# Position tables as the stationary operand, and row and column terms added inside the score banks

**Profile.** One profiled execution on the slowest core, in us unless ns is written; L12 is line 12 of the kernel. 1 busy time (PEld: TensorE's weight loads), 2 busy tenths in 40 slices (PEclk: granted clock), 3 DMA queues, 4 the chain that ended last, 5 costly groups with the idle time before them and its releaser, 6 DMA issues.

```text
span 1236.1 us, 19275 instructions
## 1 busy us (share of the span) xinstructions
PE 1198.9 (97%) x6640; PEld 970.9 (79%) x6640; DVE 697.4 (56%) x1434; ACT 475.7 (38%) x1229; POOL 641.8 (52%) x726
## 2 busy tenths in 40 slices
PE   6999999999999999999999999999998999999998
PEld 4788896478888888888878878788787878777887
DVE  7534443775665433765552577867337787458312
ACT  3611241035655410755540154545105545343312
POOL 4633389346556566656556645555564655463000
PEclk9999999999999999999999989999998999999999
DMA  5211114025666753576665357868535677720012
GB/s 186 84 44 51 35 52 122 8 65 178 189 187 180 208 167 95 151 206 178 198 181 158 96 157 211 237 197 242 174 103 161 176 209 229 208 97 1 34 35 68
DMA packets 159136, 171.81 MB, mean 139 GB/s; under 512 B 30656, under 2 KB 110176, under 8 KB 159040
## 3 DMA queue, kind: packets, MB, share of 16 engines
q1 hardware_dynamic: 148736, 163.70, 45.2%
q10 hardware_dynamic: 10304, 6.88, 1.8%
HBM read 120.20 MB, written 46.14 MB: 135 GB/s over the span
## 4 chain that ended last, share of the span: by engine, by line
PE 80%; DVE 9%; issue 4%; ACT 3%; DMA 3%; POOL 1%; SPq 1%; ACTq 0%; DVEq 0%; POOLq 0%
PE PS L1138 47%; PE PS L1786 7%; PE PS L682 7%; PE PS L962 3%; PE PS L1182 3%; PE PS L971 2%; PE PS L977 2%; PE PS L1214 2%; PE PS L1803 2%; PE PS L665 1%; PE PS L1203 1%; PE PS L1234 1%; DVE PS L1470 1%; DVE part L1530 1%; DVE bst L257 1%
## 5 line engine op out<-in xcount | busy, mean ns | idle before, releaser
L1138 PE MATMUL PS<-XB,w_hi 128*128 128x512 f32 x1024 | 334.6, 396 | 1.8 <-POOL w_lo L228 1.2
L226 POOL CAST w_hi<-w_raw 128x512 fp32r<-128x512 f32 x195 | 124.6, 639 | 298.6 <-PE PS L1138 214.8
L228 POOL TENSOR_TENSOR w_lo<-w_raw,w_hi 128x512 fp32r<-128x512 f32 x195 | 256.8, 1317 | 15.6
L1138 PEld LDWEIGHTS PS<-XB,w_hi 128*128 128x128 f32 x1024 | 194.0, 190 | 45.7 <-issue 3.2
L1353 ACT ACTIVATE part<-PS,nmax 128x256 f32<-128x256 f32 (+1 forms) x256 | 112.4, 444 | 290.7 <-DVE nmax L1473 182.4
L1138 PE MATMUL PS<-XB,w_lo 128*128 128x512 f32 x512 | 201.1, 393 | 0.0
L1138 PE MATMUL PS<-XB,part 128*128 128x512 f32 x768 | 189.0, 395 | 0.6 <-ACT part L1387 0.6
L1138 PEld LDWEIGHTS PS<-XB,part 128*128 128x128 f32 x768 | 145.5, 191 | 31.5 <-issue 1.0
L1484 DVE STREAM_TRANSPOSE part<-part 128x384 f32<-128x384 f32 (+1 forms) x128 | 82.1, 641 | 70.2 <-ACT part L1363 68.5
L1363 ACT ACTIVATE part<-part,prec 128x256 f32<-128x256 f32 (+1 forms) x256 | 105.9, 474 | 35.3 <-DVE prec L1488 27.2
L228 POOL TENSOR_TENSOR part<-part,part 128x512 fp32r<-128x512 f32 x85 | 111.2, 1309 | 6.8
(11 more groups left out here) (135 smaller groups left out, 1800.7 us busy)
## 6 DMA issues: line engine op xcount, KB each, us to landing
w_raw<-in_w SPq DMA_DIRECT2D x187, 256.0 KB, 2.8
part<-in_w SPq DMA_DIRECT2D x85, 256.0 KB, 3.0
part<-turned SPq DMA_DIRECT2D x32, 512.0 KB, 5.5
turned<-part SPq DMA_DIRECT2D x60, 256.0 KB, 4.4
turned<-part SPq DMA_DIRECT2D x64, 192.0 KB, 3.4
part<-turned SPq DMA_DIRECT2D x32, 384.0 KB, 4.4
values<-part SPq DMA_DIRECT2D x128, 64.0 KB, 2.3
part<-values SPq DMA_DIRECT2D x32, 256.0 KB, 4.7
```

The lines of the kernel that those rows point to most:

```text
L226: pool.tensor_copy(hi, raw).then_inc(w_hi_done, 1)
L228: pool.tensor_tensor(lo, raw, hi.bitcast(F32), ALU.subtract).then_inc(w_ready, 1)
L1138: m = nc.tensor.matmul(PS[:, bank, :], wt[:, (c % 4) * P:(c % 4) * P + P], rhs(hl, c), start=c == k == 0, stop=c == CK - 1 and k == 2)
```

**Starting point.**

- time, median of 3: 1235.68 us (1235.05 to 1236.21)
- profiled execution, its own time: 1237.92 us
- span of its trace: 1236.1 us
- PE (TensorE matmul) busy: 1198.9 us, 97%
- DVE (VectorE) busy: 697.4 us, 56%
- POOL (GpSimd) busy: 641.8 us, 52%
- ACT (ScalarE) busy: 475.7 us, 38%
- share of the span in the chain that ended last: PE 80%, DVE 9%, issue 4%, ACT 3%, DMA 3%
- DMA queue q1: 148736 packets, 163.70 MB, 45.2% of 16 engines
- DMA queue q10: 10304 packets, 6.88 MB, 1.8% of 16 engines

**Reference program.**

```python
def _gn(v, G=32, eps=1e-5):
    ...
    return ((g - m) / jnp.sqrt(s + eps)).reshape(v.shape)

def _L2_conv_ref(hidden_states, qkv_w, qkv_b, proj_w, proj_b, rel_pos_h, rel_pos_w):
    ...
    q, k, v = (qkv[0], qkv[1], qkv[2])                      # 64 heads-by-images, 256 positions, 64 channels
    attn = jnp.einsum('bqc,bkc->bqk', q * scale, k)
    Rh = rel_pos_h[coords_h]
    Rw = rel_pos_w[coords_w]
    rq = q.reshape(B * nH, H, W, hd)
    rel_h = jnp.einsum('bhwc,hkc->bhwk', rq, Rh)
    rel_w = jnp.einsum('bhwc,wkc->bhwk', rq, Rw)
    attn = attn.reshape(B * nH, H, W, H, W)
    attn = attn + rel_h[:, :, :, :, None] + rel_w[:, :, :, None, :]
    attn = attn.reshape(B * nH, H * W, H * W)
    attn = jax.nn.softmax(attn, axis=-1)
    out = attn @ v
    ...
    return out @ proj_w + proj_b

x = x + _L0_conv_ref(_gn(x), ...)
x = x + _L1_conv_ref(_gn(x), ...)
x = x + _L2_conv_ref(_gn(x), ...)
x = x + _L3_conv_ref(_gn(x), ...)
```

**Patch.** The relative products swap their operands: the tables become the stationary operand, the queries of both heads and four tiles stream past in three matmuls of 128x512, one item further ahead and between the fifth and the sixth chunk of the values' product. VectorE transposes the result, and four DMAs of a quarter each store it where one did. The separate sum of row and column terms is dropped: the row term is added in the bank of the scores, the column term and the maximum come from one joint instruction per half. The exponential's scale takes the sign. The tables are multiplied by 8 once. In layer 2 the queries' evacuation and their rest move ahead of other work. Beside this, the normalisation moves to items 2 to 5 with its low half on GpSimd, the aggregation of statistics is spread over the output sums, values are taken earlier in some items, and the last stage's output products and the M products are placed in another order over four banks.

```diff
-            for o in {ITEMS - 2: (0,), ITEMS - 1: (1, 2, 3, 4, 5)}.get(i, ()):
+            for o in {ITEMS - 2: (0,), ITEMS - 1: (1, 2, 3, 4, 5, 6)}.get(i, ()):
...
-    M_AFTER = {(0, 1): (0, 1), (1, 1): (2, 3), (2, 1): (4,), (3, 1): (5, 6), (4, 1): (7, 8), (5, 1): (9,),
-               (6, 0): (10, 11), (6, 1): (12, 13), (7, 0): (14, 15), (7, 1): ()}
-    M_BANKS = (S + 3, O)
+    M_AFTER = {(0, 1): (0,), (1, 1): (1,), (2, 1): (2,), (3, 1): (3, 4), (4, 1): (5, 6, 7), (5, 1): (8, 9),
+               (6, 1): (10, 11, 12), (7, 0): (13, 14, 15), (7, 1): ()}
+    M_BANKS = (O, 1, X, S)
...
         def relative(i):
...
             pe.wait_ge(q_hi, i + 1)
             pe.wait_ge(q_lo, i + 1)
-            pe.wait_ge(v_turned, i - 1)
-            if i % PAIRS == 2:
-                pe.wait_ge(sum_done, CK * (i // PAIRS))
             pe.wait_ge(tables_ready, 1)
-            for tt in range(4):
-                for k, (x, y) in enumerate(((qh[i % 2], rel_hi), (qh[i % 2], rel_lo), (ql[i % 2], rel_hi))):
-                    for hh in range(2):
-                        rows = slice(64 * hh, 64 * hh + 64)
-                        to = PS[:, REL[hh], 64 * tt:64 * tt + 64].rearrange("p (t n) -> p t n", t=2)
-                        m = nc.tensor.matmul(to, x[rows, tt * P:tt * P + P], y[rows, :, 32 * hh:32 * hh + 32],
-                                             start=k == 0, stop=k == 2)
-                        if (tt, k) == (3, 2):
-                            m.then_inc(rel_done, 1)
+            for k, (x, y) in enumerate(((rel_hi, qh[i % 2]), (rel_lo, qh[i % 2]), (rel_hi, ql[i % 2]))):
+                m = nc.tensor.matmul(PS[:, X, :], x.rearrange("p r n -> p (r n)"), y.rearrange("p (a y x) -> p y a x", a=2, y=SIDE),
+                                     start=k == 0, stop=k == 2)
+            m.then_inc(rel_done, 1)
...
         def score_block(i):
-
             scores(i, 0)
             scores(i, 1)
-            relative(i + 1)
+
+        def values_block(i):
+
+            project(i, "V", range(0, 5))
+            relative(i + 2)
+            project(i, "V", range(5, CK))
...
-        def evac_relative(i):
...
-            for hh in range(2):
-                act.wait_ge(rel_done, 2 * (i - LO_KEYS) + hh + 1)
-                nc.scalar.activation(all_rel[:, :, :, hh, :],
-                                     PS[:, REL[hh], 0:4 * 64].rearrange("p (t a n) -> p t a n", t=4, a=2), ACT.Copy).then_inc(rel_evac, 1)
-            strips_to_dram(act, i)
...
-            if i == LAST:
+            early = i and j == 0 or i >= LAST - 1
+            if early:
                 take_v(i - 1)
             exps(i, 3)
+            if layer_of(i) == 2:
+                evac_q(i + 2)
             normalize(i, 3)
             evac_k(i + 1)
-            if 0 < i < LAST:
+            if i and not early:
                 take_v(i - 1)
-            if 1 <= j <= 4:
-                for c in (2 * j - 2, 2 * j - 1):
+            if 2 <= j <= 5:
+                for c in (2 * j - 4, 2 * j - 3):
                     norm.y(nc.scalar, s + 1, c)
...
             else:
-                dve.wait_ge(rel_sum, n - 4 * LO_KEYS + 1)
-                nc.vector.scalar_tensor_tensor(scores, scores, SCALE, both_rel[:, n % 2, :, :, :].rearrange("p a h w -> p (a h w)"),
-                                               ALU.mult, ALU.add).then_inc(rel_added, 1)
+                a, hh = k // 2, k % 2
+                dve.wait_ge(strips_in[a], 16 * 4 * (i - LO_KEYS + 1))
+                of_row, of_col = (own_rel[:, r, 2 * a:2 * a + 2, 32 * hh:32 * hh + SIDE] for r in range(2))
+                whole = scores.rearrange("p (a h w) -> p a h w", a=2, h=SIDE)
+                of_row = of_row.rearrange("p a (h w) -> p a h w", w=1).broadcast_to([P, 2, SIDE, SIDE])
+                nc.vector.tensor_tensor(whole, whole, of_row, ALU.add).then_inc(rel_added, 1)
                 dve.wait_ge(rel_added, n - 4 * LO_KEYS + 1)
-                last = nc.vector.tensor_reduce(nmax[:, k, :], scores.rearrange("p (a n) -> p a n", a=2), AX, ALU.max, negate=True)
+                for qt in range(2):
+                    tile = whole[:, qt, :, :]
+                    of_key = of_col[:, qt, :].rearrange("p (h w) -> p h w", h=1).broadcast_to([P, SIDE, SIDE])
+                    last = nc.vector.tensor_tensor_reduce(tile, tile, of_key, -SCALE, 3.0e38, ALU.add, ALU.min,
+                                                          accum_out=nmax[:, k, qt:qt + 1])
             last.then_inc(p_max, 1)
...
-        def sum_relative(i, k):
-
-            if i == ITEMS or layer_of(i) == 1:
+        def turn_relative(i):
+
+            if i >= ITEMS or layer_of(i) == 1:
                 return
...
-            nc.vector.tensor_tensor(both_rel[:, n % 2, :, :, :], of_row, of_col, ALU.add).then_inc(rel_sum, 1)
+            dve.wait_ge(rel_done, i - LO_KEYS + 1)
+            if i > LO_KEYS:
+                dve.wait_ge(strips_out, 64 * (i - LO_KEYS))
+            nc.vector.transpose(all_rel, PS[:, X, :]).then_inc(rel_evac, 1)
...
             invert_sums(i, 3)
+            if layer_of(i) == 2:
+                rest_of_q(i + 2)
             turn_probs(i, 3)
...
-                for c in (2 * j - 2, 2 * j - 1):
-                    norm.rest(s + 1, c)
-            rest_of_q(i + 2)
+            if layer_of(i) == 1:
+                rest_of_q(i + 2)
...
                 for o in range(CK):
                     add_out(s - 1, o)
-                    if o:
-                        stats_of(s - 1, o - 1)
-                stats_of(s - 1, CK - 1)
-                norm.aggregate(s + 1, range(CK), 16)
+                    stats_of(s - 1, o)
+                    norm.aggregate(s + 1, (o,), 2 * o + 2)
+            if j == 1:
                 norm.group_stats(s + 1)
...
-        whole = strips[buf].rearrange("(t p) n -> p t n", p=P)
-        sp.dma_start(whole, all_rel[:, :, :, :, :].rearrange("p t a b n -> p t (a b n)")).then_inc(strips_out, 16)
+        rows = strips[buf].rearrange("(ax y) n -> ax y n", y=SIDE)
+        for b in range(4):
+            src = all_rel[32 * b:32 * b + 32, :].rearrange("p (y n) -> p y n", y=SIDE)
+            sp.dma_start(rows[:, :, 32 * b:32 * b + 32], src).then_inc(strips_out, 16)
...
             for s in range(4):
-                if n == (slots[(PAIRS * s + 3, "Q"), 0] if s else slots[(2, "Q"), 0]):
+                if n == slots[(PAIRS * s + 2, "K"), 0] + 8:
                     norm.power(s + 1)
-            if n == slots[(ITEMS - 1, "Q"), 0]:
+                for j in range(2, 6):
+                    if n == slots[(PAIRS * s + j + 1, "K"), 0] + 8:
+                        for c in (2 * j - 4, 2 * j - 3):
+                            norm.rest(nc.gpsimd, s + 1, c)
+            if n == slots[(ITEMS - 1, "V"), 0]:
                 masked_factor(pool, 0)
```

More of the change, by code:

```diff
@@ L188, in build @@
                     take((s - 1, "O", o), STAGES[s - 1][0], "O", o)
-            for o in {ITEMS - 2: (0,), ITEMS - 1: (1, 2, 3, 4, 5)}.get(i, ()):
+            for o in {ITEMS - 2: (0,), ITEMS - 1: (1, 2, 3, 4, 5, 6)}.get(i, ()):
                 take((3, "O", o), 2, "O", o, (0,))
         for o in range(CK):
-            take((3, "O", o), 2, "O", o, (1,) if o < 6 else range(2))
+            take((3, "O", o), 2, "O", o, (1,) if o < 7 else range(2))
         slot_of, turn_of, landed_at, before_it = [], [], [], []
@@ L414, in head, with rest @@
                 nc.scalar.activation(self.out(t, 0, c), self.ytmp[:, c % 2, :], ACT.Copy).then_inc(self.hi, 1)
[L416 to L420, removed]
+            def rest(self, eng, t, c):
+                eng.wait_ge(self.y_dve, CK * t + c + 1)
+                eng.wait_ge(self.hi, CK * t + c + 1)
+                eng.tensor_tensor(self.out(t, 1, c), self.ytmp[:, c % 2, :], self.out(t, 0, c).bitcast(F32),
+                                  ALU.subtract).then_inc(self.lo, 1)
             def ready(self, t, c):
@@ L770, in later_layers @@
     rel_hi, rel_lo = (carve(16000 + P * i, [P, 2, 64], F32R) for i in range(2))
-    all_rel = carve(19456, [P, 4, 2, 2, 32])
+    all_rel = carve(19456, [P, HALF])
     own_rel = carve(22016, [P, 2, 4, 48])
@@ L1022, in lambda_dve @@
                 add_y(*later[c + 1])
-            norm.rest(0, c)
+            norm.rest(nc.vector, 0, c)
         for k in later:
@@ L1108, in later_layers @@
     S, PT, O, X = 2, 4, 6, 7
-    REL = (X, 0)
     LO_KEYS = 2 * PAIRS
@@ L1224, in relative @@
             pe.wait_ge(q_lo, i + 1)
-            pe.wait_ge(v_turned, i - 1)
-            if i % PAIRS == 2:
-                pe.wait_ge(sum_done, CK * (i // PAIRS))
             pe.wait_ge(tables_ready, 1)
-            for tt in range(4):
-                for k, (x, y) in enumerate(((qh[i % 2], rel_hi), (qh[i % 2], rel_lo), (ql[i % 2], rel_hi))):
-                    for hh in range(2):
-                        rows = slice(64 * hh, 64 * hh + 64)
-                        to = PS[:, REL[hh], 64 * tt:64 * tt + 64].rearrange("p (t n) -> p t n", t=2)
```

(107 more changed lines are left out.)

29 lines of the change are left out of this document (9 added, 20 removed).

**Estimate beforehand.** TensorE, busy for 97% of the span, was taken to bound the kernel, so only its work and idle time count. The sum was 1235.7 - 9 - 12 - 4 - 3 + 3, about 1210 us, range 1198 to 1227.

**Effect.** Faster: a run takes 2.9% less time than it did.

The changed kernel takes 1200.55 us (median), the kernel before 1235.95 us in the same comparison: ratio 0.9706, 95% interval 0.9678 to 0.9734. That is 35.4 us less; 1210 us was predicted. One of its four executions (1692.78 us at a mean granted clock of 0.657) was disturbed and is left out of the ratio. The spans of the two traces differ by 1236.1 - 1198.4 = 37.7 us; the profiled execution of before, at 1237.92 us, was itself 2 us over its median.

What follows compares the result with a forecast made beforehand.

Steps and rivals of the forecast that it cites:

- Cheaper relative products: TensorE, each item: 24 matmuls of 1.26 us become three costing 0.69 us; sixteen items give back about 9 us.
- Waits for the values' transpose and the slow matmuls behind them: TensorE before the relative products: 7.7 us idle in four places plus about 9 us of slower matmuls; 12 of 17 back.
- The caution: Of the 17 us in waits for the values' transpose and slow matmuls, only 12 us were expected back.
- The reason given: VectorE loses the separate sum and two low halves; the new products wait only for the queries, whose evacuation comes earlier.
- VectorE's saving: Dropping the separate sum, 64 x 0.975 us, saves 3.8 us an item; joint instructions about equal the 0.69 us reduction.
- The normalisation: VectorE loses two low halves in normalising items; GpSimd, at 52%, has room for them.
- Values copied earlier at stage ends: Stage ends: taking values earlier may save 4 of the 4.7 us TensorE waits before the attention products.
- The tail: End of the kernel: its new order saves about 3 us.
- Costs: Smaller strip packets, four DMAs issued by ScalarE and layer 1's late query evacuation: 3 us set against the gains.
- Layer 1's late query evacuation: The first two relative products still stand behind it; TensorE may wait 1 to 2 us each.
- The strongest way to the other side: Packets delay weights and strips, or low halves hold up weight splits: 60 us lost against 28 gained, about 1268 us.

**Why the prediction was right, and where it was too small.**

The direction, the bound and the mechanism held: TensorE sets the time, and the change took waits and matmul time off it. The time of 1200.55 us lay inside the range of 1198 to 1227 us, but 9 us below the 1210 us that was named; 26 us of gain were forecast and 35.4 came.

**The main cause.** TensorE's relative products stood behind VectorE's transpose of the values, and in four items of layer 2 VectorE finished it late. TensorE waited there for 7.7 us, and with the slower matmuls behind three of these waits 16.8 us were lost, the largest piece of the 37.7 us between the two traces. VectorE was late in two ways. In the two largest places (waits of 2.5 us, 12.0 of the 16.8 us) it began late, behind the output sums of the stage before and their statistics: its first addition came 4.5 us after TensorE's scores (700.76 against 696.25) where 1.5 is usual, and as the item also normalised, the values were turned 21.5 us later, at 722.25. TensorE had been ready at 720.01. As an estimate from these rows, a start on time or an item without normalisation (18.9 us) would each have been enough. In the other two places (4.8 us) VectorE's fixed order was itself too long: 22.65 us (768.71 to 791.36) and 22.17 us in items that normalise, while TensorE needs 21.28.

The runs bear this out from both sides. With the normalisation alone moved as in the change, in the kernel before, VectorE began 1.8 us after the scores, both waits of 2.5 us were gone, and the kernel took 1227.69 us, 11.0 us less; waits of 1.5 and 1.3 us stayed behind items of 22.7 and 22.5 us. After the whole change VectorE takes 18.7 us in such an item against 20.79 of TensorE, and these waits are gone. In the changed kernel, putting back the wait alone, the wait with the separate sums, or the low half alone on VectorE left the ratio at 0.9703, 0.9711 and 0.9703, against 0.9706 of the change. All three together gave 0.9787, 1211.42 us: VectorE's item took 22.2 us, and TensorE waited for the values' transpose in eight items, 9.1 us in all. So in the changed kernel no single one of these pieces matters; what counts is when VectorE starts an item and how long it then takes, with a product of TensorE behind its end. Two things stay open. That run rebuilt waits by length, and neither the late start nor the half-clock time that followed the waits before; these shares are read from traces. And the change with only its normalisation left as before was not run.

**Cheaper relative products, forecast about 9 us.** Three matmuls of 128x512 take 0.72 us where 24 small ones took 1.26. An item became 0.49 us shorter, 7.8 us over sixteen. Right, a little too high.

**Waits for the values' transpose and the slow matmuls behind them, forecast 12 of about 17 us.** This term was mis-sized by 4.8 us: all of it came, 16.8 us by the lead over the four items. The caution was for new waits, and none of that kind came. The reason given was right in part. The prediction let the separate sum and the new place of the products end these waits, and did not read VectorE's late start; the run with the normalisation alone shows that the two largest waits end without either.

**VectorE's saving, forecast 3.8 us an item, with the joint instructions as long as the reduction.** This step failed. The joint instructions and their accumulator reads take 1.18 us a bank against 0.69, which takes back 4 x 0.49 = 2 us of an item. It did no harm, because load is not what shortened VectorE's item: with the sums put back as dead work it went from 18.7 to 19.2 us only. The sums mostly fill time in which VectorE waits for others.

**The normalisation.** The prediction counted two low halves off VectorE and gave the move of the normalisation no gain of its own. It is the largest piece measured alone, the 11.0 us above.

**Values copied earlier at stage ends, forecast 4 of 4.7 us.** Too low by as much. The waits came to 6.9 us and not 4.7, since a further one of 2.2 us, ahead of the last attention product of layer 1, stands on another line of the view. Together with slow matmuls behind two of them the traces show 8.8 us: 3.8 at the end of layer 1, 2.3 a stage later and 2.7 in the last stage. The early copy alone, in the kernel before, gave 5.7 us (3.6 to 7.9), with a new wait of 1.7 us for the last keys; in the changed kernel that wait is 1.3 us.

**The tail, forecast 3 us.** From the probabilities times values of item 30 to the end the lead grows by 2.5 us.

**The second item of a stage,** not in the sum: short waits of 0.52 and 0.59 us for ScalarE's copy of the relative products went, 1.6 us by the lead. This is not the clock, which was at 1.00 there (703 to 709 us). They also went with the normalisation alone moved, where VectorE starts earlier.

**Costs, forecast 3 us.** They hardly came. The smaller packets show (10304 became 35648 on that queue, its share went from 1.8% to 3.0%), yet a block of weights lands 2.9 us after its issue, against 2.8, and TensorE waits 1.3 us for split weights against 1.4. GpSimd's 32 low halves took 1.29 us each without idle time ahead of them. Layer 1's late query evacuation cost nothing: TensorE is busy for 240.0 of the 240 us from 350 to 590 in both, and the first relative products start right behind the projection.

The terms as the traces give them, 7.8 + 16.8 + 8.8 + 1.6 + 2.5, make 37.5 of the 37.7 us between the spans. The other way to read the same time is by kind: TensorE's idle time went from 37.2 to 21.3 us (15.9), time lost to the lower clock is 11.9 less, and matmul work 7.8. That makes 35.6 and leaves 2.1 us without a place.

The strongest way to the other side, packets or low halves that hold up the weights by 2.5 us an item, did not show at all. The sum was still partly lucky: the waits for the values ended in good part by a piece that had no gain in it.

**What to carry to other kernels.**

Compare, item by item, when the helper engine starts and how long it then takes in its fixed order with the item of the bounding engine, and look where the bounding engine first stands behind the helper. Here work added to a helper item of 18.7 us was free at 19.2 and 19.5 us against 20.79, and cost 9.4 us in all at 22.2; and an item of 21.5 us stopped TensorE because it began 3 us late. Load alone does not tell; look for gaps in the helper's timeline before counting what an instruction moved or removed is worth. When waits of an engine are summed, read every line of that kind, since one cause can stand under several.

**What was not expected of the hardware.**

Whether the clock falls behind a wait did not follow the wait's length. Before, the granted mean of the stretch fell with waits of 2.21, 2.50, 2.50, 0.96 and 2.21 us (to 0.89, 0.79, 0.80, 0.83 and 0.79), yet it stayed at 1.00 behind one of 1.70 us, and 216 matmuls behind another of 2.21 us ran at the usual 0.228 us each (872.28, 49.25 us in the chain). In the changed kernel with the wait, the sums and the low half put back, eight waits of 0.76 or 1.36 us left it at 1.00; in the kernel before with the normalisation alone moved, waits of 1.52 and 1.27 us brought it to 0.89 over 16 us. These figures are averages over stretches of 8 to 17 us; from 723 to 729 us, behind the first wait for the values, the granted clock was 0.50. The Trainium skill, TensorE: Matmul & The Clock Gate, Part 1, gives the array two states, 1.2 GHz cold and 2.4 GHz warm. The trace agrees, with 0.50 and 1.00.

The same VectorE addition of two SBUF operands, the separate sum of 128x512, took from 648 to 1805 ns, 975 on average; the row addition that replaced it in the banks, with one operand in PSUM, took 666 to 733 ns, and the joint instructions 431 to 467. The Trainium skill, SBUF — State Buffer, section Who interferes with whom, says that a VectorE instruction with two SBUF inputs contends with a GpSimd instruction that reads SBUF, and one with at most one SBUF input outside the two-port modes does not. The spreads agree with it, but no run here took GpSimd's work away, so the cause of the spread is not shown.
